# A decoder layer: self attention scores in row tiles on two banks, and the last step of the layer norms on GpSimd

## What was changed

The self scores of a tile read only the feature rows that `rows_of` names, as the cross scores do. The tiles are taken in a new order, `SELF_ORDER`, and TensorE issues the tiles of two groups in turns, one into g0 and one into g1; so four groups become two halves, the first at step 0 and the second at step 1. ScalarE writes the exponentials back to the tile's own place, and TensorE waits for all four groups before it transposes them. The last step of the three layer norms, (x - mean) times the inverse deviation, moves from VectorE to GpSimd, right behind the two steps that make the inverse deviation.

```diff
+SELF_ORDER = [0, 7, 1, 8, 2, 9, 5, 12, 4, 11, 3, 10, 6, 13]
...
 @block.gpsimd
-            def rstd(n, seq):
+            def layernorm(n, seq, r, ready):
 
                 pool.wait_ge(stats_ready[n], seq.at(1, 1))
                 nc.gpsimd.tensor_tensor(ln_ve[n][:, :], ln_mv[n][:, 1:2], eps_col[:, :], ALU.add).then_inc(var_ready[n], 1)
                 pool.wait_ge(var_ready[n], seq.at(1, 1))
                 nc.gpsimd.tensor_tensor(ln_rs[n][:, :], ln_ve[n][:, :], minus_half[:, :], ALU.pow)\
                     .then_inc(rstd_ready[n], 1)
+                scaled_by = seq.at(1, 1)
+                pool.wait_ge(consts, CONSTS)
+                pool.wait_ge(rstd_ready[n], scaled_by if isinstance(scaled_by, int) else pool.to_reg(scaled_by))
+                nc.gpsimd.tensor_scalar(r[:, :], r[:, :], ln_mv[n][:, 0:1], ln_rs[n][:, :], ALU.subtract, ALU.mult)\
+                    .then_inc(ready, 1)
...
                         if C:
-                            rstd(1, C)
+                            layernorm(1, C, x2[C.par], x2_ready)
                     if s == 4:
                         if D_:
-                            rstd(2, D_)
+                            layernorm(2, D_, xo, xo_ready)
                         if A:
-                            rstd(0, A)
+                            layernorm(0, A, x1, x1_ready)
...
 @block.scalar, self_exp
-                tiles = range(GROUP * g, min(TILES, GROUP * g + GROUP))
-                for t in tiles:
-                    last = nc.scalar.activation(e_self[:, t, :], banks[which][0][:, T * (t - tiles[0]):T * (t - tiles[0]) + T],
-                                                ACT.Exp, bias=nmax_self[:, t:t + 1])
+                for n, at in enumerate(range(GROUP * g, min(TILES, GROUP * g + GROUP))):
+                    last = nc.scalar.activation(e_self[:, SELF_ORDER[at], :], banks[which][0][:, T * n:T * n + T],
+                                                ACT.Exp, bias=nmax_self[:, at:at + 1])
...
 @block.vector
-            def layernorm(n, seq, r, ready):
-                dve.wait_ge(rstd_ready[n], seq.at(1, 1))
-                nc.vector.tensor_scalar(r[:, :], r[:, :], ln_mv[n][:, 0:1], ln_rs[n][:, :], ALU.subtract, ALU.mult)\
-                    .then_inc(ready, 1)
...
-                        if at == (3, 2) and C:
-                            layernorm(1, C, x2[C.par], x2_ready)
...
-                        if at == (4, 2) and D_:
-                            layernorm(2, D_, xo, xo_ready)
-                        if at == (5, 0) and A:
-                            layernorm(0, A, x1, x1_ready)
...
 @block.tensor
-            def self_scores(A, g):
-                which = f"g{g % 2}"
-                may_fill(pe, which, A, f"sc{g}")
-                for n, t in enumerate(range(GROUP * g, min(TILES, GROUP * g + GROUP))):
-                    c = t // TPC
-                    lhs = qd_self[:, c, :, :].rearrange("p h t -> p (h t)")[:, P * (t % TPC):P * (t % TPC) + P]
-                    last = mm(banks[which][0][:, T * n:T * n + T], [(lhs, qk_s[:, DC + c, :])])
-                last.then_inc(banks[which][2], 1)
+            def self_scores(A, half):
+
+                may_fill(pe, "g0", A, f"sc{2 * half}")
+                may_fill(pe, "g1", A, f"sc{2 * half + 1}")
+                for n in range(GROUP):
+                    for which, at in (("g0", 2 * half * GROUP + n), ("g1", (2 * half + 1) * GROUP + n)):
+                        if at >= TILES:
+                            continue
+                        t = SELF_ORDER[at]
+                        c, rows = t // TPC, rows_of(t)
+                        lhs = qd_self[rows, c, :, :].rearrange("p h t -> p (h t)")[:, P * (t % TPC):P * (t % TPC) + P]
+                        ins = mm(banks[which][0][:, T * n:T * n + T], [(lhs, qk_s[rows, DC + c, :])])
+                        if at in (2 * half * GROUP + GROUP - 1, min(TILES, (2 * half + 2) * GROUP) - 1):
+                            ins.then_inc(banks[which][2], 1)
...
                             self_scores(A, 0)
                         if D_:
                             gates(D_, "wbcB")
+                    if s == 1:
+                        if D_:
+                            down(D_, range(2, 3))
                         if A:
                             self_scores(A, 1)
-                    if s == 1:
-                        if D_:
-                            down(D_, range(2, 3))
-                        if A:
-                            self_scores(A, 2)
-                            self_scores(A, 3)
...
                     if s == 2:
                         if A:
+                            is_drained(pe, "g1", A, "sc3")
                             self_probs(A, 0)
                             self_probs(A, 1)
```

More of the change, by code:

```diff
@@ L47, in rows_of @@
 def rows_of(t):
-    first, last = P * (t % (len(TILE_ORDER) // DC)), P * (t % (len(TILE_ORDER) // DC)) + P - 1
+    first = P * (t % (len(TILE_ORDER) // DC))
+    last = first + P - 1
     lo, hi = HD * (first // T), HD * (last // T) + HD
@@ L1006, in iteration @@
                             gates(D_, "wbcB")
-                        if A:
-                            self_scores(A, 1)
                     if s == 1:
@@ L1012, in iteration @@
                         if A:
-                            self_scores(A, 2)
-                            self_scores(A, 3)
+                            self_scores(A, 1)
                         if C:
```

## What the kernel has to compute

```python
def _layernorm(x, axis=-1, eps=1e-05):
    m = jnp.mean(x, axis=axis, keepdims=True)
    v = jnp.var(x, axis=axis, keepdims=True)
    return (x - m) / jnp.sqrt(v + eps)

# self attention: q, k, v of 16 heads from x
scores = jnp.einsum('bhqd,bhkd->bhqk', q, k) * scale
attn = jax.nn.softmax(scores, axis=-1)        # the window of 128 covers all 112 tokens
out = jnp.einsum('bhqk,bhkd->bhqd', attn, v)
...
x = _layernorm(x + self_attention(x))
x = _layernorm(x + cross_attention(x, ctx))   # top 32 of 375 scores
x = _layernorm(x + ffn(x))                    # ffn(t) = t + gated sum of two experts
```

## Where the time went without the edit

| | before |
|---|---|
| median of three runs | 1231.22 us (1230.07 to 1234.36) |
| the profiled execution, its time | 1235.2 us |
| its span | 1233.4 us |
| mean granted clock of TensorE | 0.954 |
| TensorE matmuls busy | 1114.0 us, 90% |
| VectorE busy | 1026.8 us, 83% |
| ScalarE busy | 803.1 us, 65% |
| GpSimd busy | 461.3 us, 37% |

### Its profile

One profiled execution on the slowest core, in us unless ns is written; L12 is line 12 of the kernel. 1 busy time (PEld: TensorE's weight loads), 2 busy tenths in 40 slices (PEclk: granted clock), 3 DMA queues, 4 the chain that ended last, 5 costly groups with the idle time before them and its releaser, 6 DMA issues.

```text
span 1233.4 us, 26896 instructions
## 1 busy us (share of the span) xinstructions
PE 1114.0 (90%) x8452; PEld 918.2 (74%) x8452; DVE 1026.8 (83%) x3175; ACT 803.1 (65%) x1982; POOL 461.3 (37%) x710
## 2 busy tenths in 40 slices
PE   3658699999998999989998999989998999999797
PEld 2445478887887888878887878878887888877685
DVE  0389999999997999979998899979999899999410
ACT  1345577686866687666767677666867668675542
POOL 2023225344342535235342525334352434434233
PEclk8978899999998999989999999989999999989798
DMA  3052000000101010000101010010101000000000
GB/s 108 24 219 83 5 25 6 8 26 5 29 5 31 2 29 5 18 19 5 29 2 32 4 29 5 7 29 5 29 2 30 6 8 26 5 6 5 1 5 4
DMA packets 23712, 28.33 MB, mean 23 GB/s; under 512 B 14488, under 2 KB 20352, under 8 KB 23296
## 3 DMA queue, kind: packets, MB, share of 16 engines
q1 hardware_dynamic: 22240, 16.63, 5.1%
q10 hardware_dynamic: 1312, 9.73, 1.9%
HBM read 20.83 MB, written 1.84 MB: 18 GB/s over the span
## 4 chain that ended last, share of the span: by engine, by line
PE 66%; ACT 13%; DVE 11%; issue 7%; SPq 1%; DMA 1%; POOL 1%; ACTq 0%; DVEq 0%; POOLq 0%
PE y_ps L840 18%; PE g L774 15%; PE z_ps L774 9%; PE t_ps L826 6%; PE s_ps L774 6%; PE z_ps L852 5%; DVE topn L656 4%; DVE left L664 3%; ACT hid L471 2%; PE g L810 2%; ACT L590 2%; ACT L587 2%; ACT e_all L434 2%; PE g L852 1%; ACT kT L491 1%
## 5 line engine op out<-in xcount | busy, mean ns | idle before, releaser
L664 DVE MATCH_REPLACE8 left<-topn,left 128x375 f32<-128x375 f32 x672 | 353.3, 533 | 0.0
L656 DVE MAX8 topn<-left 128x8 f32<-128x375 f32 x672 | 344.3, 540 | 3.8
L338 POOL TENSOR_TENSOR e_all<-e_all,e_left 128x375 f32<-128x375 f32 x224 | 216.4, 987 | 116.1 <-ACT e_left L426 114.6
L840 PE MATMUL y_ps<-ew_s,hid 128*112 128x256 f32 x1024 | 240.6, 385 | 0.0
L409 ACT ACTIVATE pT<-t_ps 125x384 f32<-125x384 f32 x224 | 112.6, 503 | 147.9 <-PE t_ps L826 146.4
L840 PEld LDWEIGHTS y_ps<-ew_s,hid 128*112 128x112 f32 x1024 | 177.2, 179 | 40.1 <-issue 5.2
L650 DVE MAX8 top<-s_ps 128x8 f32<-128x375 f32 x224 | 114.4, 546 | 67.3 <-PE s_ps L774 64.3
L331 POOL TENSOR_TENSOR nmax<-top,minus_one 128x2 f32<-128x2 f32 x112 | 21.4, 191 | 396.9 <-DVE top L650 396.7
L826 PEld LDWEIGHTS t_ps<-ident,e_all 128*125 128x125 f32 x672 | 98.6, 193 | 71.4 <-issue 62.5
L357 POOL TENSOR_TENSOR hid<-hid,gate_bc 128x448 f32<-128x448 f32 x128 | 141.1, 1135 | 26.5 <-ACT gate_bc L409 26.5
L826 PE MATMUL t_ps<-ident,e_all 128*125 128x128 f32 x672 | 123.4, 294 | 20.7 <-ACT pT L409 18.4
(11 more groups left out here) (128 smaller groups left out, 1536.2 us busy)
## 6 DMA issues: line engine op xcount, KB each, us to landing
ew_s<-in_ew ACTq DMA_DIRECT2D x2, 4096.0 KB
ctxT_s<-in_ctxT SPq DMA_DIRECT2D x16, 375.0 KB, 3.6
qd_self<-qk_s SPq DMA_DIRECT2D x128, 14.0 KB, 1.8
qd<-attT SPq DMA_DIRECT2D x128, 14.0 KB, 1.8
x<-in_x SPq DMA_DIRECT2D x16, 112.0 KB, 2.1
x0T<-in_xT SPq DMA_DIRECT2D x16, 112.0 KB, 2.2
out_x<-xo SPq DMA_DIRECT2D x16, 112.0 KB, 1.9
wqkv_s<-in_wqkv SPq DMA_DIRECT2D x1, 768.0 KB, 4.9
```

What stands on the lines that cost most here:

```text
L338: nc.gpsimd.tensor_tensor(e_all[p][:, j, :], e_all[p][:, j, :], e_left[:, j, :], ALU.subtract)\
L656: found[j] = step(nc.vector.max(topn[:, j, :], left[p][:, j, :]))
L664: ins = nc.vector.match_replace(left[p][:, j, :], topn[:, j, :], left[p][:, j, :], LOWEST)
L840: last = nc.tensor.matmul(y_ps[0:T, 0:D], hid[:, e, c, :], ew2_s[:, e, c, :], start=False, stop=(e == NE - 1 and c == HC - 1))
```

## Measured

Slower: a run takes 0.87% more time than it did.

| | before | after |
|---|---|---|
| median | 1230.14 us (12 runs, 1227.53 to 1235.92) | 1242.20 us (12 runs, 1237.84 to 1245.00) |
| ratio to before | | 1.0087, 95% interval 1.0073 to 1.0101 |
| span of the profiled execution | 1233.4 us | 1242.3 us |
| mean granted clock of TensorE | 0.954 | 0.933 |
| VectorE busy | 1026.8 us | 1013.6 us |

What follows compares the result with a forecast made beforehand. The prediction took the chain of waits to run mostly through TensorE. Pairing saves 16 us, waiting for banks costs 3, VectorE gives 5, GpSimd costs 2: 16 us saved, 1231 to 1215 us, range 1203 to 1228 us.

Steps and rivals of the forecast that it cites:

- the price of that wait: GpSimd's step right ahead of the negated maximum for the cross exponentials: 0.15 us a sequence, 2 us in all.
- the factor 0.66 that paired cross scores show: On TensorE, a paired 32-row couple took 0.83 us against 1.26 us for a couple using all 128 rows.
- The 0.2 us a sequence priced for waiting on whole halves: Self scores: the second half waits until both banks of the first are emptied, 3 us in all.
- 16 - 3 = 13: TensorE's self scores: pairing 12 of 14 tiles saves 16 us over 16 sequences; waiting for emptied banks costs 3 us.
- VectorE's saving: Three layer-norm steps of some 0.4 us leave VectorE; only 0.32 us seen on the chain counts: 5 us.
- The other side that the forecast named: Slower end, 1243 us: pairing hides nothing and GpSimd's step delays each negated maximum by 0.727 us; slower had chance 0.08.
- the 3 us of waiting: Cost on the self scores: the second half waits for both banks of the first, 0.2 us a sequence.
- the 5 us of VectorE: Gain from layer-norm steps leaving VectorE, counting only the 0.32 us seen on the chain.
- the main sum: Whole kernel: 16 - 3 + 5 - 2 = 16 us saved, 1231 to 1215 us.

Runs made afterwards that it cites:

- the row tiles alone: The changed kernel with the last step of the layer norms put back on VectorE, scores still in row tiles and halves: 1227.04 us, 0.9964 of before.

## Review

### Why the prediction was wrong

Forecast were 1215 us, 16 us less than before; measured were 12 us more.

**The main cause is the place of one GpSimd instruction.** The last step of the first layer norm stands right ahead of the negated maximum that ScalarE needs for the exponentials of the cross scores. It takes 1225 ns, so ScalarE waits 1.6 us for that maximum in each sequence (25.5 us in all, 0.3 us before; all its idle time ahead of these exponentials is 36.4 us, and 20.8 us with the step moved), and the copy of the keys behind it comes 0.97 us later. TensorE waits for that copy: between 200 and 1000 us, 11 times and 11.1 us in all, 3.8 us before. With nothing changed but that this one step stands behind the negated maximum, that wait of TensorE's all but goes and the kernel took 1222.5 us instead of 1242.2, which is 0.9930 of the kernel before (interval 0.9907 to 0.9954) instead of 1.0087. That is 19.7 of the 27 us between the forecast and the result; 2 us were forecast for it.

**The step that failed is the price of that wait.** The forecast saw that one of GpSimd's steps would stand right ahead of the negated maximum, and put 0.15 us a sequence on it, 2 us in all, by a sum over a tile of the same size (0.727 us) that it took to run mostly while GpSimd waits anyway. The step took 1.7 times as long, 1.23 us, and 0.97 us of it reached the copy of the keys. Little could be hidden there: GpSimd has the inverse deviation at the very time at which VectorE ends the two maxima from which the negated maximum is made (589.25 and 589.32 us in one sequence). The trace before shows how little: GpSimd idled for 0.18 us ahead of the negated maximum, and ScalarE began 0.28 us after its end, at 583.48 us, since it also waited for VectorE. Even a step of 0.727 us would have cost some 0.47 us a sequence by an estimate, 0.727 less the 0.26 us that were hidden of the real one. The whole kernel lost 19.7 us by the place of the step, more than 16 times 0.97 us: 12.2 of the 18.7 us between the two profiled executions lie in the twelve steady iterations, 1.02 us each, the others before and behind them. With the layer norms moved alone and the scores left as they were, the kernel took 1245.9 us, 1.0102 of before. The Trainium skill ("GPSIMD Engine Reference", Key points) says that VectorE is about twice as fast for elementwise work. Measured here are 1225 ns against 413 ns on VectorE, 3.0 times, for this operation with two scalars per partition; the measurement decides.

**The row tiles save on TensorE what was forecast, but only part of it reaches the end.** Forecast was 1.0 us a sequence, by the factor 0.66 that paired cross scores show. The three stretches of self scores took 3.47 us on the chain before, the two stretches after take 2.43 us. The sum is right partly by luck: the first half took 1.17 us instead of 2.15, a factor of 0.54, and the second half 1.26 us instead of 1.32. The saving in the first half agrees with the Trainium skill ("TensorE: Matmul & The Clock Gate", Part 3: Packing small matmuls), by which matmuls on different row groups run at the same time. With the row tiles alone, twelve steady iterations took 829.1 us instead of 839.4, 0.86 us each. The 0.2 us a sequence priced for waiting on whole halves does not show in the steady iterations: between 200 and 1000 us TensorE sat idle for 0.0 us ahead of the matmuls of the self scores, before and after. The longest such wait, of 2.9 us, stands in the first sequence. Over the whole kernel the row tiles alone took 1227.0 us, 0.9964 of before (interval 0.9933 to 0.9995): some 4 us less, where 16 - 3 = 13 were forecast. The first iteration, which took 36.7 us instead of 32.1, gives part of the steady saving back; the rest of the shortfall was not traced.

**VectorE's saving was sized about rightly and lost by the order.** Forecast were 5 us in 16 sequences from the steps that leave VectorE. With GpSimd's first step behind the negated maximum, the twelve steady iterations took 823.8 us, against 829.1 with row tiles and the layer norms on VectorE: 5.3 us, 0.44 us each where 0.32 were counted. The medians of the two kernels lie 4.5 us apart (1222.5 and 1227.0), with intervals that overlap. With the step ahead of the maximum the iterations took 836.0 us.

**Not in the forecast: the granted clock in the first sequence.** No other sequence fills TensorE's waits there. In the kernel before, TensorE rested for 7.0 us up to 25.9 us, its granted clock fell to 0.50 (1.2 GHz), and while it ran the 28 records of the scores nearly without a gap the clock rose to 1.00 (2.4 GHz) by 33 us. After the change the scores are shorter and come in two halves with a wait of 2.9 us between them, and the clock stays at 1.2 GHz longer, at 0.50 up to 39 us and again from 45 to 48 us. TensorE by stretches (stretch, us, busy us and records, granted clock, DMA), before and then after:

```profile
30.00:36.00 6.00, 4.68 (x28) 0.81 0.00 0
36.00:42.00 6.00, 3.56 (x46) 1.00 0.00 0
42.00:50.00 8.00, 6.11 (x28) 1.00 0.02 4
...
30.00:36.00 6.00, 2.97 (x15) 0.50 0.00 0
36.00:42.00 6.00, 5.36 (x49) 0.61 0.00 0
42.00:50.00 8.00, 6.21 (x15) 0.63 0.01 2
```

The Trainium skill ("TensorE: Matmul & The Clock Gate", What's actually happening) calls the throttled state the default, which activity releases; the trace agrees. With the row tiles alone, VectorE's first iteration took 36.7 us instead of 32.1, and the filling of the pipeline (up to VectorE's fourth iteration) 186.6 us instead of 182.3; with useless matmuls in three of the first sequence's waits the granted clock was 1.00 up to 42 us, the first iteration took 32.8 us and the filling 183.6 us. So, in one execution of each, 3.0 of the 4.3 us came back with the clock. It is not the whole loss in the filling, which was 8.1 us after the full change: 4.7 of them lie in the second and third iteration, as they do with the layer norms moved alone.

**The other side that the forecast named** was 1243 us, from pairs that hide nothing and GpSimd's step in full. The time came out there by luck, by another sum: the pairs do hide, and the step is longer than was thought. Its own sum also leaves out the 3 us of waiting and the 5 us of VectorE that the main sum has, and comes to 1241 us with them.

What stays open: after the change the rest of the run, from VectorE's sixteenth iteration on, was 4.2 us longer than before, at a mean granted clock of 0.90 instead of 0.93, and with the one step behind the maximum it was 5.1 us shorter, at 0.93. But this part took 211.7 us in one execution of the kernel before and 208.4 in another that differs from it in the first sequence alone, so the 4.2 us are hardly more than such a spread, and which wait lowers the clock there was not isolated.

### What to carry to other kernels

Work that is moved to an idle engine is priced by what stands behind it in that engine's order, not by the engine's idle share: GpSimd was busy for 37% of the span, and one step of 1.2 us ahead of a small result that ScalarE, and TensorE behind it, wait for cost 20 us over 16 sequences against the same step behind it. The free time ahead of that result can be read from the trace before. Take the duration of an operation from the same operation, since the sum used here in its stead took 0.73 us where the step took 1.23. And where a kernel is filled step by step, look at the granted clock of the first stretch too: here shorter scores with a wait between them went with a longer stretch at 0.50, and some 3 us of the steady saving were paid back at the start.

### What was not expected of the hardware

- A scaling of a 112x256 f32 tile by two scalars per partition took 1225 ns on GpSimd, with little spread over 48 of them (1219 to 1233 ns), while a sum of a tile of the same size took 731 ns.
- All of the saving of the row tiles is in the first half: its 16 records stood on the chain with 1.17 us where two groups of 8 took 1.08 and 1.07 us. The second half, with two pairs and two tiles that use all rows, took 1.26 us for 12 records against 1.32 us. Why its two pairs bring so little was not tried.
- With 17 useless matmuls of 128x375 in the first sequence the kernel with row tiles alone took 0.9921 of the kernel before, against 0.9964 without them. These two intervals overlap; the profiled executions show the gain in the filling, 183.6 us instead of 186.6.
